# An eight-core decoder kernel: first loads reordered, rotary halves exchanged by a TensorE product, GELU output rounded in three steps on two engines

**Profile.** The page is one execution under the profiler, slowest core; times in us unless marked ns, Lnnn a source line. Parts: engine busy times, 40 slices in busy tenths (PEclk is TensorE's granted clock), DMA queues, the critical chain, the costliest instruction groups (busy, mean ns, idle before and its releaser), DMA issues.

```text
span 348.2 us, 7593 instructions; the slowest of 8 cores (343.0 to 348.2 us)
## 1 busy us (share of the span) xinstructions
PE 315.9 (91%) x2887; PEld 220.1 (63%) x2888; DVE 271.0 (78%) x623; ACT 218.1 (63%) x486; POOL 84.8 (24%) x88
## 2 busy tenths in 40 slices
PE   7597799999999999999999899999999999997473
PEld 7475466665564455678787665665677777775232
DVE  4749976877987988225245898999899999998795
ACT  2324246677568668761640565577989999992552
POOL 1305302110020011001524200020158556753100
PEclk9969699999999999999999999999999999999989
DMA  5998513044263016004367550003000300000001
GB/s 140 247 177 221 153 49 94 3 85 98 45 177 91 3 24 193 3 2 154 79 178 218 176 131 11 3 4 93 2 2 3 92 3 2 2 1 3 0 0 62
DMA packets 30176, 26.31 MB, mean 76 GB/s; under 512 B 3714, under 2 KB 26402, under 8 KB 30114
## 3 DMA queue, kind: packets, MB, share of 16 engines
q1 hardware_dynamic: 28540, 23.72, 25.3%
q0 software_dynamic: 1600, 2.10, 3.2%
HBM read 13.87 MB, written 0.52 MB: 41 GB/s over the span
## 4 chain that ended last, share of the span: by engine, by line
PE 71%; DVE 14%; DMA 5%; issue 3%; SPq 3%; ACT 3%; POOL 1%; POOLq 0%; ACTq 0%; DVEq 0%
PE bank L1333 12%; PE acc L1403 9%; PE e L1358 9%; PE e L1372 8%; PE bank L1300 5%; PE bank L1437 5%; PE acc L1392 4%; PE bank L1422 4%; DMA weights<-in_w_attn 4%; PE bank L1446 3%; SPq L698 3%; PE bank L1316 2%; PE bank L1410 2%; PE bank L1337 2%; DVE top L1095 2%
## 5 line engine op out<-in xcount | busy, mean ns | idle before, releaser
L1095 DVE TENSOR_REDUCE top<-bank 128x1 f32<-128x512 f32 (+3 forms) x152 | 91.0, 652 | 12.6 <-PE bank L1337 7.0
L916 ACT ACTIVATE probs_area<-e 128x512 f32<-128x512 f32 (+1 forms) x160 | 81.3, 552 | 23.0 <-PE e L1358 12.5
L1333 PE MATMUL bank<-ks,qs 98*128 98x512 bf16 (+3 forms) x256 | 69.4, 347 | 3.6 <-DVE v L1070 1.6
L1358 PE MATMUL e<-qs,ks 101*128 101x256 bf16 (+1 forms) x320 | 53.0, 263 | 1.0 <-ACT probs_area L916 0.5
L829 POOL TENSOR_TENSOR probs_area<-probs_area,gT 128x512 f32<-128x512 f32 x32 | 41.0, 1280 | 43.0 <-ACT probs_area L938 42.8
L931 ACT ACTIVATE gated_area<-bank,top 128x512 f32<-128x512 f32 x64 | 44.6, 713 | 1.5 <-DVE top L1092 1.4
L1092 DVE CUSTOM_DVE_ANT_0 bank<-bank,mneg 128x512 f32<-128x512 f32 x64 | 42.9, 709 | 0.5 <-PE bank L1333 0.5
L1358 PEld LDWEIGHTS e<-qs,ks 101*128 101x128 bf16 x320 | 25.1, 98 | 23.1 <-ACT probs_area L916 9.9
L1403 PE MATMUL acc<-probs_area,v 128*32 128x256 f32 (+1 forms) x640 | 39.4, 364 | 0.0
L1372 PE MATMUL e<-ident,gated_area 128*128 128x128 f32 x256 | 35.9, 277 | 0.2 <-DVE probs_area L1119 0.2
L1333 PEld LDWEIGHTS bank<-ks,qs 98*128 98x128 bf16 x256 | 24.1, 100 | 17.8 <-issue 3.7
(11 more groups left out here) (130 smaller groups left out, 519.0 us busy)
## 6 DMA issues: line engine op xcount, KB each, us to landing
ks<-parts_k SPq DMA_DIRECT2D x42, 128.0 KB, 2.5
qs<-parts_q SPq DMA_DIRECT2D x42, 128.0 KB, 2.4
weights<-in_w_attn SPq DMA_DIRECT2D x8, 512.0 KB, 5.5
ffn_area<-in_w SPq DMA_DIRECT2D x2, 1024.0 KB, 6.5
bias_row<-in_b_attn SPq DMA_DIRECT2D x4, 256.0 KB, 5.9
gT<-in_gT SPq DMA_DIRECT2D x1, 1024.0 KB, 8.0
ks<-gT SPq DMA_DIRECT2D x6, 128.0 KB, 2.5
qs<-gT SPq DMA_DIRECT2D x6, 128.0 KB, 2.4
```

The costliest lines, as they stand in the source:

```text
L916: nc.scalar.activation(self.probs[:, u % PROBS, 2 * i:2 * i + 2, q0:], self.e[(2 * u + i) % E_BANKS][:, :, q0:], ACT.Exp, scale=ISCALE).th ...
L1095: ins = nc.vector.tensor_reduce(out, bank[:, 0:keys * len(heads)].rearrange("p (h c) -> p h c", c=keys), AX.X, ALU.max)
L1333: ins = mm(bank[:, k * keys:(k + 1) * keys], self.qs[0:K_SEARCH, half_of(n), h, qt * P:(qt + 1) * P], self.ks[0:K_SEARCH, attention_of(n) ...
L1358: ins = mm(e[:, hh, q0:], self.ks[0:K_ALL, attention_of(n) % 2, h, kt * P:(kt + 1) * P], self.qs[0:K_ALL, half_of(n), h, q0:], start=hh == ...
```

**Old kernel.**

| | us |
|---|---|
| measured times, 3 runs | 354.09, 371.58, 371.08 (median 371.08) |
| profiled execution, its own time | 350.0 |
| its span on the slowest core (core 2) | 348.2 |
| spans of the eight cores | 343.0 to 348.2 |
| TensorE busy with products | 315.9 (91%) |
| VectorE, ScalarE, GpSimd busy | 271.0, 218.1, 84.8 |
| the chain that ended last, by engine | TensorE 71%, VectorE 14%, DMA 5% |

**Task.**

```python
def rope(Y):
    ...
    Y2 = jnp.concatenate([-Y[..., d // 2:], Y[..., :d // 2]], axis=-1)
    return Y * cos + Y2 * sin

# last feed-forward block: bitlinear(gelu(bitlinear(x, w1)), w2), 256 -> 1024 -> 256
def _quant_act(x):
    scale = 127.0 / jnp.clip(jnp.max(jnp.abs(x), axis=-1, keepdims=True), EPS, None)
    xq = jnp.clip(jnp.round(x * scale), -128.0, 127.0) / scale
    ...
```

**Modification.** Four things change. The first loads get another order: the value and output weights of the first attention and the constants come ahead of the second half of the rotary table, and what the cross attention needs is issued behind the stacking of unit 0 or of unit 1. The exchange of the halves of the heads leaves VectorE's shuffle: a float32 product with a permutation matrix, which ScalarE makes from the identity, writes the exchanged rows to a bank; and the splitting of k of unit 0 goes from GpSimd to VectorE. In the last block the rounding becomes `hmax` (VectorE: maximum and scale), `hscale` (ScalarE: scale and add the magic number) and `hclip` (VectorE: subtract, clip, cast), and the two halves get buffers of their own. Twelve idle products stand on TensorE between the hidden products of unit 10 and the transposes of unit 11. All priorities in `HURRY` are other numbers, which also reorders the engines in the middle of the program.

```diff
-LATE_VO = [("stack", 0, "q", 2), ("stack", 0, "k", 2)]
+PARTS_BY_DVE = (0,)
+IDLE = 12
 WARM = 15
 PROBS = 4
 KEPT, TURNED = 6, 3
...
-             **{("k", n): v for n, v in {0: 445000, 1: -500, 2: -5500, 3: 247100, 6: -183500, 7: -700, 8: 2700, 9: 3000}.items()},
...
+             **{("k", n): v for n, v in {0: -17700, 1: 172900, 2: 11300, 3: -13000, 6: 300, 7: -30300, 8: 63800, 9: 22100}.items()},
...
-        op(("load_qk", 0), "sp", 500, after=[("load_ident",)], work=1900)
-        op(("load_bias", 0), "sp", 500, after=[("load_qk", 0)], work=700)
-        op(("load_rope", 0), "sp", 600, after=[("load_bias", 0)], work=1500)
-        op(("load_x", 1), "sp", 500, after=[("load_rope", 0)], work=1700)
-        op(("load_rope", 1), "sp", 1200, after=[("load_x", 1)], work=1500)
-        op(("load_ctx",), "sp", 1200, after=[("load_rope", 1)], work=1600)
-        op(("load_qk", 1), "sp", 500, after=[("load_ctx",)], work=1900)
-        op(("load_bias", 1), "sp", 500, after=[("load_qk", 1)], work=300)
-        op(("load_consts",), "sp", 2000, after=[("load_bias", 1)], work=1650)
-        op(("load_vo", 0), "sp", 1050, after=[("load_consts",)], work=3500)
-        op(("load_vo", 1), "sp", 1050, after=[("load_vo", 0)] + LATE_VO, work=3500)
+        op(("load_qk", 0), "sp", 500, after=[("load_ident",)], work=3000)
+        op(("load_bias", 0), "sp", 500, after=[("load_qk", 0)], work=1300)
+        op(("load_rope", 0), "sp", 500, after=[("load_bias", 0)], work=900)
+        op(("load_x", 1), "sp", 500, after=[("load_rope", 0)], work=1000)
+        op(("load_vo", 0), "sp", 1500, after=[("load_x", 1)], work=3300)
+        op(("load_consts",), "sp", 1600, after=[("load_vo", 0)], work=3500)
+        op(("load_rope", 1), "sp", 500, after=[("load_consts",)], work=1050)
+        op(("load_ctx",), "sp", 700, after=[("load_rope", 1), ("stack", 0, "q", 2), ("stack", 0, "k", 2)], work=1800)
+        op(("load_qk", 1), "sp", 700, after=[("load_ctx",)], work=3500)
+        op(("load_bias", 1), "sp", 700, after=[("load_qk", 1)], work=800)
+        op(("load_vo", 1), "sp", 1500, after=[("load_bias", 1), ("stack", 1, "q", 2), ("stack", 1, "k", 2)], work=3300)
...
+        op(("swap", 0), "act", 350, [("load_ident",)])
...
                 other = ("rope_add", n - 1, x)
-                op(("rope_turn", n, x), "dve", 1300, [("take", n, x), ("load_rope", half), other if n else None], late=-550)
-                op(("rope_sin", n, x), "dve", dve(512), [("rope_turn", n, x)])
-                op(("rope_add", n, x), "dve", dve(512), [("rope_sin", n, x)])
+                op(("rope_turn", n, x), "pe", 900, [("take", n, x), ("swap", 0)], drain=("rope_sin", n, x))
+                op(("rope_sin", n, x), "dve", dve(512), [("rope_turn", n, x), ("load_rope", half), other if n else None])
+                op(("rope_cos", n, x), "dve", dve(512), [("rope_turn", n, x), ("load_rope", half)])
+                op(("rope_add", n, x), "dve", dve(512), [("rope_sin", n, x), ("rope_cos", n, x)])
                 cast_from = ("rope_add", n, x)
-            sub, cost = ("dve", dve(512)) if x == "q" else ("pool", pool(512))
+            sub, cost = ("dve", dve(512)) if x == "q" or n in PARTS_BY_DVE else ("pool", pool(512))
...
-            op(("turn_q", n), "pe", 430, [("xround", n)], drain=("take_q", n))
+            if half:
+                op(("idle",), "pe", 2600, after=[("hidden", n - 1, t, c) for t in range(TH) for c in range(2)])
+            op(("turn_q", n), "pe", 430, [("xround", n)], after=[("idle",)] * half, drain=("take_q", n))
             op(("take_q", n), "act", act(512), [("turn_q", n)])
             for t in range(TH):
                 for c in range(2):
                     op(("hidden", n, t, c), "pe", 500, [("take_q", n), ("quant_w", 0, 2)], drain=("gelu", n, t, c))
-                    op(("gelu", n, t, c), "act", 600, [("values", *last_cell(second_half(ALIBI))), ("hidden", n, t, c)] + ([("hround", n - 1, t)] if half else []))
-                op(("hround", n, t), "dve", 3400, [("gelu", n, t, c) for c in range(2)] + ([("turn_h", n - 1, t)] if half else []))
-                op(("turn_h", n, t), "pe", 700, [("hround", n, t)], drain=("take_h", n, t))
-                op(("take_h", n, t), "act", act(1024), [("turn_h", n, t)] + ([("out2", n - 1, t)] if half else []))
+                    op(("gelu", n, t, c), "act", 600, [("quant_w", 1, 2)] * half + [("values", *last_cell(second_half(ALIBI))), ("hidden", n, t, c)])
+                op(("hmax", n, t), "dve", 1950, [("gelu", n, t, c) for c in range(2)])
+                op(("hscale", n, t), "act", act(1024), [("hmax", n, t)])
+                op(("hclip", n, t), "dve", 760, [("hscale", n, t)])
+                op(("turn_h", n, t), "pe", 700, [("hclip", n, t)], drain=("take_h", n, t))
+                op(("take_h", n, t), "act", act(1024), [("turn_h", n, t)])
...
-        old = self.ks[:, 0].rearrange("p h c -> p (h c)")
-        self.h = old[:, 0:4 * HID1].bitcast(F32).rearrange("p (t c) -> p t c", t=TH)
-        self.hq = old[:, 4 * HID1:6 * HID1].rearrange("p (t c) -> p t c", t=TH)
-        self.hqT = old[:, 6 * HID1:8 * HID1].rearrange("p (t h c) -> p t h c", t=TH, h=NH1)
+        old = [self.ks[:, 0].rearrange("p h c -> p (h c)"), self.ffn_area[:].bitcast(BF16)]
+        self.h = [m[:, 0:4 * HID1].bitcast(F32).rearrange("p (t c) -> p t c", t=TH) for m in old]
+        self.hq = [m[:, 4 * HID1:6 * HID1].rearrange("p (t c) -> p t c", t=TH) for m in old]
+        self.hqT = [m[:, 6 * HID1:8 * HID1].rearrange("p (t h c) -> p t h c", t=TH, h=NH1) for m in old]
+        self.magic = sb("magic", [P, 1], F32)
...
+            if kind == "swap":
+                if self.unmet(act, "load_ident"):
+                    act.wait_ge(*self.ended("load_ident"))
+                halves = [m[:].rearrange("p (b s i) -> p b s i", s=2, i=8) for m in (self.swap, self.ident)]
+                for s in range(2):
+                    ins = nc.scalar.activation(halves[0][:, :, s], halves[1][:, :, 1 - s], ACT.Copy)
+                ins.then_inc(done, 1)
...
                 if half_of(n):
-                    if self.unmet(act, "hround", n - 1, t):
-                        act.wait_ge(*self.ended("hround", n - 1, t))
-                nc.scalar.activation(self.h[:, t, c * S:(c + 1) * S], self.bank_of(*op)[:], ACT.Gelu,
+                    if self.unmet(act, "quant_w", 1, 2):
+                        act.wait_ge(*self.ended("quant_w", 1, 2))
+                nc.scalar.activation(self.h[half_of(n)][:, t, c * S:(c + 1) * S], self.bank_of(*op)[:], ACT.Gelu,
                                                  scale=self.xback[:, half_of(n), t:t + 1]).then_inc(done, 1)
+            elif kind == "hscale":
+                t = op[2]
+                if self.unmet(act, "hmax", n, t):
+                    act.wait_ge(*self.ended("hmax", n, t))
+                h = self.h[half_of(n)][:, t]
+                nc.scalar.activation(h, h, ACT.Identity, bias=self.magic[:], scale=self.hst[:, TH * half_of(n) + t, 3:4]).then_inc(done, 1)
             elif kind == "take_h":
                 t = op[2]
                 if self.unmet(act, "turn_h", n, t):
                     act.wait_ge(*self.ended("turn_h", n, t))
-                if half_of(n):
-                    if self.unmet(act, "out2", n - 1, t):
-                        act.wait_ge(*self.ended("out2", n - 1, t))
-                nc.scalar.activation(self.hqT[:, t].rearrange("p h c -> p (h c)"), self.bank_of(*op)[:].bitcast(BF16), ACT.Copy).then_inc(done, 1)
+                nc.scalar.activation(self.hqT[half_of(n)][:, t].rearrange("p h c -> p (h c)"), self.bank_of(*op)[:].bitcast(BF16), ACT.Copy).then_inc(done, 1)
...
+        nc.vector.memset(self.magic[:], MAGIC)
...
-            elif kind == "rope_turn":
-                x = self.f32_of(n, op[2])
-                prev = (n - 1, op[2])
-                if self.unmet(dve, "take", n, op[2]):
-                    dve.wait_ge(*self.ended("take", n, op[2]))
-                if self.unmet(dve, "load_rope", half_of(n)):
-                    dve.wait_ge(*self.ended("load_rope", half_of(n)))
-                if prev[0] >= 0:
-                    if self.unmet(dve, "rope_add", *prev):
-                        dve.wait_ge(*self.ended("rope_add", *prev))
-                nc.vector.stream_shuffle(self.turned[op[2]], x, [i ^ 8 for i in range(32)]).then_inc(done, 1)
-                nc.vector.tensor_tensor(x, x, self.cos[:, None, self.columns(n)].broadcast_to([P, F, HALF]), ALU.mult).then_inc(chain, 1)
-                dve.wait_ge(chain, next(count))
             elif kind == "rope_sin":
-                turned = self.turned[op[2]]
                 if self.unmet(dve, "rope_turn", *op[1:]):
                     dve.wait_ge(*self.ended("rope_turn", *op[1:]))
                 if self.unmet(dve, "load_rope", half_of(n)):
                     dve.wait_ge(*self.ended("load_rope", half_of(n)))
```

(67 more changed lines are left out.)

4 lines of the change are left out of this document (2 added, 2 removed).

**Effect.** The edit saved 0.6% of the run time.

The changed kernel took 349.44 us (median of 20 runs) beside 352.94 us of the kernel before (20 runs). The ratio is 0.994, with a 95% interval of 0.9915 to 0.9966: a gain of 0.6%, about 2 us, within 2%. Some executions of either kernel show a lower granted clock on the cores of one die or of both and take some per cent longer: the ratios and the medians of the executions that count leave them out, and where a profiled execution was one of them, a core that had kept its clock is read.

The account below looks back on a forecast made before the run. TensorE was taken to bound the middle and VectorE the end, with DMA saturated at the front. About 3 us (front), 2 to 2.5 (end) and nothing (middle) made 5.5 us, from 371.08 to near 365 us, range 344 to 372.

Parts of the forecast that it names:

- the front: Kernel start: about 7 us of TensorE idle and slow-clock time regained, less 3.7 for added products, leaves about 3 us.
- the end: Last block, bound by VectorE: four scalings (3.0 us) leave it, GELU waits no more; 2 to 2.5 us gained.
- the reordered middle: Middle of the kernel, bound by TensorE with the same work in another order: no gain taken, plus or minus 4 us.
- the outcome held most likely: Whole kernel: time within 2% of before, chance 0.56, beside 0.37 for faster and 0.07 for slower by over 2%.
- The absolute figure, 365 us: Whole kernel: about 5.5 us (1.6% of the span) less, applied to the median of 371.08 us.
- search begin 5 us earlier: Front: cross-attention loads put behind the stacking of q let search begin some 5 us before its 31.3 us.
- the price of the four permutation products: Front: four float32 products of about 0.9 us each add 3.7 us to TensorE, the engine that bounds.
- the scaling on ScalarE: End: the last tile pays about 1.0 us on ScalarE instead of 0.75 us, and two more handovers.
- The idle products: Last block: they fall into time in which TensorE waits anyway; no cost was given.

**Why the prediction was wrong in size.**

The prediction took 3 us for the front, 2 to 2.5 us for the end and nothing for the reordered middle, 5.5 us or 1.6% together. Measured was a gain of 0.6% (ratio 0.994, 0.9915 to 0.9966), about 2 us. The direction was right, and so was the outcome held most likely, within 2%; the size was not. The absolute figure, 365 us, was scaled from the first three times of the kernel before, median 371.08 us; over 20 runs that kernel has a median of 352.94 us. That the measured 349.44 us lies in the range of 344 to 372 us owes something to a range made wide enough for the spread of those three times.

**The step that failed is the term for the middle, taken as zero, and it is the main cause of the small gain.** The change replaces all priorities of the scheduler in the program, and the order that comes out for the second layer costs about 2 us, where the rest of the change gains 3 to 4 us. From the last product of unit 5's down projection (the end of the first layer) to the first transpose of unit 10 (the last feed-forward block) the median of the eight cores took 136.0 us before and 138.8 us after, with the same work on TensorE but for one value projection exchanged for an equal one. With the operations between the output projections of unit 3 and unit 9 put back into the old order alone, this stretch took 136.2 us and the kernel 347.19 us instead of 349.39 us: 2.2 us faster, with a ratio of 0.9911 to the kernel before. By the ratios alone (0.9911 and 0.994, whose intervals overlap) the order costs about 1 us. The median core is the sharper evidence: over the timed executions it took 342.9 us with the old order in the middle, 344.95 us after and 346.05 us before.

Two things in the stretch were seen. TensorE stood for 1.31 us before the transposes of unit 9's input, which VectorE normalised later than the order asked; in the old order it waited 0.19 us, and this holds on all eight cores. And the output projection of unit 9 ran at half the granted clock on five of the eight cores, in up to 3.53 us instead of 1.99 us; before, it did so on none, and with the old order put back on one. Together they are near the 2.8 us. Why the clock fell there is not shown.

**The front: the early start came, but its worth at the end is not settled.** The prediction had search begin 5 us earlier; it began 4.9 us earlier on the median core (31.2 to 26.3 us). With the cross-attention loads put ahead of the value weights again, search on core 0 started at 31.03 us instead of 25.91 us, and the kernel took 354.24 us, 4.85 us more (3.7 us by the ratios). So the order of the loads is what the early start hangs on. But the new order also moved four projections of the cross attention to later places, two behind the start of search and two behind unit 0's output projection, which the prediction did not have. The lead was 3.7 us at unit 0's output projection (60.0 to 56.3 us), and where the moved work had been done as well, at the last product of unit 5's down projection, 0.8 us (183.1 to 182.3 us). The timed executions say more: their median core went from 346.05 to 344.95 us, and with the middle at plus 2.8 and the end at minus 1.0 the front is left with an estimated minus 2.9 us. The predicted 3 us lie at the upper end of what was measured, 0.8 to 2.9 us.

One part of the front's sum was the price of the four permutation products, taken as 3.7 us because TensorE bounds. They last 1.02 us each, somewhat over the 0.9 us predicted, but with the shuffle back on VectorE and the products cut to 8 columns the kernel took 351.88 us, 2.5 us more and not less. TensorE had 2.7 us less work up to the output projection of unit 0, and reached it 2.3 us later (58.6 against 56.3 us). What bounds there is VectorE, and what the four shuffles cost on it had no term of its own in the sum: it came without a wait from the rotary work to the first row maximum of search, and by as much later (30.05 against 27.7 us), with four shuffles of 0.72 us more to do. TensorE's clock fell beside it. On core 0 its wait before the first search product was 4.76 us instead of 2.38 us, the granted clock from 26 to 31.3 us was 0.54 (nearly all at 1.2 GHz) instead of 0.62, and the first four search products took 0.59 us instead of 0.38 us. In the Trainium skill, TensorE: Matmul & The Clock Gate, section "What's actually happening", the rule is that "the default state is throttled, and activity releases the throttle"; that agrees with the slower products behind the longer wait here. A further run, with the shuffle on VectorE and unread products of full length on TensorE, took 349.87 us and reached the output projection at 58.6 us: 3.2 us of added work cost nothing there, and the higher clock that went with it gained nothing there. So the permutation products pay by relieving VectorE of the shuffles. That the whole kernel was still 2.0 us faster with the unread products than without them is not explained; the intervals of the two overlap.

**The end: the mechanism was right, the net was smaller.** VectorE was said to bound the end, and moving its scaling to ScalarE to give 2 to 2.5 us. From unit 10's first transpose to the end the median core took 25.3 us before and 24.2 us after, so 1.0 us was gained. The missing part is VectorE's waits: it came to the end of its last rounding 1.4 us earlier (18.35 instead of 19.76 us after that transpose), and not 3.0 us, since it now waits for ScalarE three times on the way (0.71, 0.46 and 0.37 us on core 0), where before its roundings followed one another without a gap. The work behind the last rounding took 5.6 instead of 5.5 us. The sum had 1.0 us for the scaling on ScalarE; it took 1.24 us. By the Trainium skill, ScalarE: Activation LUTs, section "What ACT_TABLE_LOAD costs", an instruction of 1024 columns with two pointer operands (here bias and scale) comes to an estimated 186 + 2 x 93 + 0.833 x 1024 = 1225 ns, and the trace agrees (1.24 us). With the scaling back on VectorE the kernel took 351.74 us, 2.35 us more, and the stage 26.2 us. That overstates the worth of the move: VectorE's last rounding came only 1.2 us later, and about 1 us was lost behind it, where the last output products ran at half the granted clock (3.55 us instead of 2.04 us for sixteen). VectorE's order, which puts a row maximum ahead of the rounding of unit 11's input, is not what cost the end its gain: with the rounding first the time was the same (350.10 us), since TensorE then waited 3.27 us for ScalarE, which has its own order.

**The idle products** were said to fall into time in which TensorE waits. With one of them instead of twelve the time was 349.54 us beside 349.39 us, so this held.

**What to carry to other kernels.**

A change that touches a scheduler's priorities is a change of everything that is scheduled: price the reordered stretch by itself, or run it with the order kept, before crediting or blaming the parts that have names. Putting one stretch back into its old order is a cheap experiment and gave the clearest answer here. Compare milestones only where both kernels have done the same work: a lead of 3.7 us was 0.8 us once the work that had been moved was done. And work added to the engine that bounds the whole kernel can cost nothing in a stage where this engine still waits for others; ask stage by stage what it waits for.

**What the runs showed of the hardware that was not expected.**

Four products of 1.02 us each, added to TensorE while it waited for transfers and VectorE, cost no time at all up to the first output projection (58.6 us with and without them, the shuffle on VectorE in both; TensorE's busy time grew by 3.2 us). The clock of TensorE went both ways behind small changes: with twelve idle products the eight hidden products of unit 11 took 1.89 us on one core and 3.54 us on another, and behind the fast ones the next sixteen products took 3.42 us instead of 1.99 us, with the same end time. The same eight products of unit 9's output projection, behind the same wait of 0.69 us, took 1.99 us on three cores of one execution and 3.12 to 3.53 us on the other five. On one core a load of x that came late held VectorE for 9.0 us, since its order is fixed; rotary work that stood behind it in that order had its first input about 3 us before the load arrived.
